# A fused graph GRU: GpSimd's extra work spread out, shift and weight low parts moved to GpSimd, head loads reordered, the last z in halves

### Which function is being tuned?

```python
h = relu(layernorm(x))                      # x: 128 graphs x 128 nodes x 128 features, f32
A = (adj != 0)                              # 128 x 128 x 128, int32
for i in range(3):
    m = einsum('bnd,de->bne', h, weight[i])
    aggr = einsum('bst,bsd->btd', A, m)
    gi = aggr @ w_ih.T + b_ih
    gh = h @ w_hh.T + b_hh
    r = sigmoid(i_r + h_r)
    z = sigmoid(i_z + h_z)
    n = tanh(i_n + r * h_n)
    h = (1 - z) * n + z * h
out = x + h
```

### Which lines change?

It changes which engine does some of the work and in which order. The shift of the layer norm goes from VectorE to GpSimd (two small products), and so do the low parts of the second and third layers' folded weights; two adjacency casts of the second batch in the head go to VectorE, and the casts and additions left on GpSimd change slots. In the head some loads are issued behind transposes, and aggregation comes ahead of two folds. In the last slot z is made in halves in two PSUM tensors, both resets precede the next-to-last state, and x is added to the second half of z h on GpSimd.

```diff
-SHIFT_AT = (0, 3, 6, 9)
-H32_AT = (6, 7, 10, 14)
+H32_AT = (6, 7, 10, 13)
-POOL_CAST_AT = (None, None, 12, 13)
+POOL_CAST_AT = (None, None, 10, 13)
 SECOND = {
...
-    FIRST_HI_AT: (6, 8, 9, 11), FIRST_LO_AT: (7, 9, 10, 12), H32_AT: (9, 10, 11, 14),
+    FIRST_HI_AT: (6, 8, 9, 11), FIRST_LO_AT: (7, 9, 10, 12), H32_AT: (9, 10, 12, 13),
+    VECTOR_CAST_AT: (8, 11, 9, 12), POOL_CAST_AT: (),
 }
...
+        def half_z(part):
+            return (z_ps if part == 0 else fold_ps)[:, half(part)]
...
             load_adj(0, 1)
+            sp.wait_ge(head_lo, parts_to(0))
+            turn_into_hT(0)
             load_x(0, 3)
             load_adj(0, 2)
+            sp.wait_ge(head_lo, parts_to(1))
+            turn_into_hT(1)
             load_adj(0, 3)
-            for j in range(TILES):
-                sp.wait_ge(head_lo, parts_to(j))
-                turn_into_hT(j)
-                if j < 2:
-                    load_x(1, j)
+            sp.wait_ge(head_lo, parts_to(2))
+            turn_into_hT(2)
+            load_x(1, 0)
+            sp.wait_ge(head_lo, parts_to(3))
+            turn_into_hT(3)
+            load_x(1, 1)
...
-                    pe.wait_ge(adj_ready[TILES - 1], 1)
+                    pe.wait_ge(adj_ready[2], 1)
...
-                    product(z_ps[:, :], whh, hT[:, l, j], 1, last=False)
+                    if final(kind, t):
+                        for part in range(2):
+                            product(half_z(part), whh, hT[:, l, j, :, half(part)], 1, last=False)
+                            product(half_z(part), wgi[:, l], agg[:, :, half(part)], 1, first=False).then_inc(z_made, 1)
+                    else:
+                        product(z_ps[:, :], whh, hT[:, l, j], 1, last=False)
...
             keep_warm(WARM_FOLDED)
+            aggregate(HEAD, 0, 0)
             pe.wait_ge(next_loaded, 16)
             fold(1)
             fold(2)
-            keep_warm(WARM_FOLDED)
-            aggregate(HEAD, 0, 0)
...
-            pe.wait_ge(wlo_ready, 3)
+            pe.wait_ge(next_split, 1)
...
+            agg_hi(0, 0)
             head_first_hi(1)
-            agg_hi(0, 0)
             wgi_hi(0)
...
             head_norm(2, 0)
+            head_norm(2, 1)
             act.wait_ge(bias_ready, 2)
             r_sigmoid(0, 0)
-            for q in range(1, QUAD):
-                head_norm(2, q)
+            head_norm(2, 2)
+            head_norm(2, 3)
+            head_first_hi(2)
             agg_hi(0, 1)
             z_sigmoid(0, 0)
-            head_first_hi(2)
             tanh(0, 0)
...
                 if next_to_final(kind, t):
-                    last_reset(b, t + 1, 0)
+                    for part in range(2):
+                        last_reset(b, t + 1, part)
...
                 dve.wait_ge(q_ready, steps_to(b, t) + 1)
-                dve.wait_ge(xt_loaded[j], loads_to(b + t // STEPS))
-                nc.vector.tensor_tensor(half_n(1), x_out[:, j, second], half_n(1), ALU.subtract).then_inc(w_made, 1)
-                dve.wait_ge(w_made, 1)
-                dve.wait_ge(halves_made, 1)
-                nc.vector.tensor_tensor(x_out[:, j, second], p_buf[:, p, second], half_n(1), ALU.add).then_inc(h_ready, 1)
+                dve.wait_ge(p_ready, steps_to(b, t) + 1)
+                nc.vector.tensor_tensor(x_out[:, j, second], p_buf[:, p, second], half_n(1),
+                                        ALU.subtract).then_inc(h_ready, 1)
...
             head_moments(2)
+            agg_lo(0, 0)
             head_first_lo(1)
-            agg_lo(0, 0)
-            split_wgi(0)
-            shifted(0, 2).then_inc(head_shift, 1)
+            split_wgi()
+            head_cast(1)
             head_stats(3)
             head_moments(3)
-            head_cast(1)
...
             reset(0, 0)
-            shifted(0, 3).then_inc(head_shift, 1)
-            head_cast(3)
+            head_first_lo(2)
             agg_lo(0, 1)
-            head_first_lo(2)
+            head_cast(2)
             new_state(HEAD, 0, 0)
...
-            split_wgi(1)
...
-            split_wgi(2)
...
+            def shifted(b, j):
+                nc.gpsimd.tensor_tensor(shift[:, j, :], mean_var[:, j, :, 0], minus_one[:, :],
+                                        ALU.mult).then_inc(mean_negated, 1)
+                pool.wait_ge(rstd_ready, tiles_to(b, j))
+                pool.wait_ge(mean_negated, shifts_to(b, j))
+                nc.gpsimd.tensor_tensor(shift[:, j, :], shift[:, j, :], rstd[:, j, :], ALU.mult).then_inc(shift_ready, 1)
...
+            def split_wgi(l):
+                pool.wait_ge(whi_ready, l + 2)
+                nc.gpsimd.tensor_tensor(wgi[:, l, 1, :], w_fold[:, l - 1, :], wgi[:, l, 0, :],
+                                        ALU.subtract).then_inc(next_split, 1)
...
+                if final(kind, t):
+                    pool.wait_ge(halves_made, 1)
+                    nc.gpsimd.tensor_tensor(p_buf[:, p, half(1)], p_buf[:, p, half(1)], x_out[:, j, half(1)],
+                                            ALU.add).then_inc(p_ready, 1)
...
             inverse_std(0, 0)
-            inverse_std(0, 1)
-            inverse_std(0, 2)
-            head_cast(2)
-            inverse_std(0, 3)
+            for j in (1, 2):
+                inverse_std(0, j)
+                shifted(0, j)
             first_h32(0, 0)
+            inverse_std(0, TILES - 1)
+            shifted(0, TILES - 1)
+            first_h32(0, 1)
             times_state(HEAD, 0, 0)
-            first_h32(0, 1)
+            head_cast(3)
+            first_h32(0, 2)
             times_state(HEAD, 0, 1)
             state_lo(0, 0)
-            first_h32(0, 2)
+            times_state(HEAD, 0, 2)
             state_lo(0, 1)
-            times_state(HEAD, 0, 2)
+            split_wgi(1)
             first_h32(0, 3)
-            for t in range(TILES - 1, FIRST):
+            for t in (3, 4):
+                slot(HEAD, 0, t)
+            split_wgi(2)
+            for t in range(TILES + 1, FIRST):
                 slot(HEAD, 0, t)
```

More of the change, by code:

```diff
@@ L38 @@
 FIRST_LO_AT = (3, 6, 9, 12)
-H32_AT = (6, 7, 10, 14)
+H32_AT = (6, 7, 10, 13)
 VECTOR_CAST_AT = (8, 11, None, None)
-POOL_CAST_AT = (None, None, 12, 13)
+POOL_CAST_AT = (None, None, 10, 13)
 SECOND = {
-    STATS_AT: (2, 4, 5, 7), MOMENTS_AT: (3, 5, 6, 8), SHIFT_AT: (4, 6, 7, 9),
+    STATS_AT: (2, 4, 5, 7), MOMENTS_AT: (3, 5, 6, 8),
     NORM_AT[0]: (4, 6, 7, 9), NORM_AT[1]: (5, 7, 8, 10), NORM_AT[3]: (6, 8, 9, 11),
-    FIRST_HI_AT: (6, 8, 9, 11), FIRST_LO_AT: (7, 9, 10, 12), H32_AT: (9, 10, 11, 14),
+    FIRST_HI_AT: (6, 8, 9, 11), FIRST_LO_AT: (7, 9, 10, 12), H32_AT: (9, 10, 12, 13),
+    VECTOR_CAST_AT: (8, 11, 9, 12), POOL_CAST_AT: (),
 }
@@ L125, in gnn_program @@
         minus_half = sbuf("minus_half", [QUAD])
+        minus_one = sbuf("minus_one", [QUAD])
         eps = sbuf("eps", [QUAD])
@@ L172, in gnn_program @@
         lo_ready, zh_made, p_ready, result_ready = sem("lo_ready"), sem("zh_made"), sem("p_ready"), sem("result_ready")
-        warm_made, relu_made, head_zero, head_shift, head_normed, head_hi, head_lo = (
-            sem("warm_made"), sem("relu_made"), sem("head_zero"), sem("head_shift"), sem("head_normed"),
+        warm_made, relu_made, head_zero, head_normed, head_hi, head_lo = (
+            sem("warm_made"), sem("relu_made"), sem("head_zero"), sem("head_normed"),
             sem("head_hi"), sem("head_lo"))
-        head_mean, head_hidden, fold_copied = sem("head_mean"), sem("head_hidden"), sem("fold_copied")
-        w_made, halves_made = sem("w_made"), sem("halves_made")
+        head_mean, mean_negated, next_split, head_hidden, fold_copied = sem("head_mean"), sem("mean_negated"), sem("next_split"), sem("head_hidden"), sem("fold_copied")
+        halves_made = sem("halves_made")
         block = ctx.enter_context(nc.Block())
@@ L215, in made_to, with shifts_to @@
             return b * TILES + (j + 1 - TILES)
+        def shifts_to(b, j):
+            return b * TILES + j
         def parts_to(j):
@@ L368, in slot @@
                     wait(pe, z_ready, steps_to(b, t - 1))
-                    product(z_ps[:, :], whh, hT[:, l, j], 1, last=False)
+                    if final(kind, t):
[4 more added lines that the diff above has]
+                        product(z_ps[:, :], whh, hT[:, l, j], 1, last=False)
                 if live(kind, t + 1):
                     aggregate(kind, b, t + 1)
-                if live(kind, t):
+                if live(kind, t) and not final(kind, t):
                     product(z_ps[:, :], wgi[:, l], agg, 1, first=False).then_inc(z_made, 1)
@@ L416, in _ @@
             slot(HEAD, 0, TILES - 1)
-            pe.wait_ge(wlo_ready, 3)
+            pe.wait_ge(next_split, 1)
             for t in range(TILES, 2 * TILES - 1):
                 slot(HEAD, 0, t)
-            pe.wait_ge(wlo_ready, 4)
+            pe.wait_ge(next_split, 2)
             for t in range(2 * TILES - 1, FIRST):
@@ L437, in norm @@
                 if q == 0:
```

(79 more changed lines are left out.)

### Where does the old version spend its time?

One profiled execution on the slowest core, in us unless ns is written; L12 is line 12 of the kernel. 1 busy time (PEld: TensorE's weight loads), 2 busy tenths in 40 slices (PEclk: granted clock), 3 DMA queues, 4 the chain that ended last, 5 costly groups with the idle time before them and its releaser, 6 DMA issues.

```text
span 437.6 us, 8225 instructions
## 1 busy us (share of the span) xinstructions
PE 428.1 (98%) x2528; PEld 214.2 (49%) x2528; DVE 344.5 (79%) x738; ACT 344.1 (79%) x621; POOL 334.7 (76%) x309
## 2 busy tenths in 40 slices
PE   8999999999999999999999999999999999999995
PEld 3445444454545555555555454545554545454542
DVE  6888896887978788787887878788797878776665
ACT  6877986888778887788878887788877888776764
POOL 2686699868797887887788787986879778786554
PEclk9999999999999999999999999999999999999999
DMA  8578543694428844387525864268542874345331
GB/s 258 109 170 205 108 115 93 165 221 112 117 73 193 215 98 120 82 213 185 115 76 134 220 149 104 89 167 215 120 120 72 190 208 81 99 96 109 85 74 72
DMA packets 120693, 59.59 MB, mean 136 GB/s; under 512 B 103520, under 2 KB 104544, under 8 KB 120672
## 3 DMA queue, kind: packets, MB, share of 16 engines
q1 hardware_dynamic: 119952, 58.48, 54.7%
q10 hardware_dynamic: 720, 0.86, 0.6%
HBM read 25.76 MB, written 8.39 MB: 78 GB/s over the span
## 4 chain that ended last, share of the span: by engine, by line
PE 87%; DVE 4%; POOL 3%; ACT 2%; DMA 2%; issue 1%; SPq 0%; DVEq 0%; POOLq 0%
PE agg_ps L332 9%; PE n_ps L316 9%; PE r_ps L316 9%; PE r_ps L318 9%; PE r_ps L317 9%; PE z_ps L318 8%; PE z_ps L317 8%; PE z_ps L316 8%; PE n_ps L318 8%; PE n_ps L317 8%; DMA w_raw<-in_packed 1%; POOL p_buf L869 1%; DMA hT<-nat 1%; DVE aggT L653 1%; DVE n_ps L703 1%
## 5 line engine op out<-in xcount | busy, mean ns | idle before, releaser
L869 POOL TENSOR_TENSOR p_buf<-z_buf,h 128x512 f32<-128x512 f32 x96 | 121.3, 1263 | 10.2 <-ACT z_buf L490 9.2
L850 POOL TENSOR_TENSOR hT<-h,hT 128x512 f16<-128x512 f32 x64 | 74.1, 1158 | 62.5 <-ACT hT L501 62.5
L691 DVE SCALAR_TENSOR_TENSOR n_ps<-z_buf,n_ps 128x512 f32<-128x512 f32 x95 | 66.0, 695 | 49.8 <-ACT n_ps L495 49.1
L495 ACT ACTIVATE n_ps<-n_ps,w_raw 128x512 f32<-128x512 f32 x95 | 62.9, 662 | 34.2 <-PE n_ps L318 34.2
L485 ACT ACTIVATE r_buf<-r_ps,bias_rz 128x512 f32<-128x512 f32 x96 | 66.0, 687 | 22.8 <-PE r_ps L318 19.5
L698 DVE TENSOR_TENSOR h<-p_buf,n_ps 128x512 f32<-128x512 f32 x94 | 64.6, 687 | 18.0 <-POOL p_buf L869 15.9
L653 DVE TENSOR_TENSOR aggT<-agg_ps,aggT 128x512 f16<-128x512 f32 x96 | 65.9, 686 | 15.2 <-ACT aggT L481 13.6
L703 DVE SCALAR_TENSOR_TENSOR n_ps<-n_ps,bias_hn,r_buf 128x512 f32<-128x512 f32 x95 | 71.6, 753 | 0.8 <-ACT r_buf L485 0.8
L490 ACT ACTIVATE z_buf<-z_ps,bias_rz 128x512 f32<-128x512 f32 x95 | 65.0, 684 | 1.5
L481 ACT ACTIVATE aggT<-agg_ps 128x512 f16<-128x512 f32 x96 | 56.3, 586 | 8.3 <-PE agg_ps L332 7.6
L332 PEld LDWEIGHTS agg_ps<-adj,nat 128*128 128x128 f16 x768 | 50.9, 98 | 22.7 <-DVE adj L640 0.2
(11 more groups left out here) (103 smaller groups left out, 821.8 us busy)
## 6 DMA issues: line engine op xcount, KB each, us to landing
adj_raw<-in_adj SPq DMA_DIRECT2D x32, 256.0 KB, 3.1
x_out<-in_x_t SPq DMA_DIRECT2D x32, 256.0 KB, 2.9
out<-x_out SPq DMA_DIRECT2D x31, 256.0 KB, 2.2
x_nat<-in_x SPq DMA_DIRECT2D x29, 256.0 KB, 2.9
nat<-hT SPq DMA_TRANSPOSE x64, 3.1
hT<-nat SPq DMA_TRANSPOSE x32, 3.2
x_nat<-in_x ACTq DMA_DIRECT2D x2, 128.0 KB, 2.9
x_nat<-in_x SPq DMA_DIRECT2D x2, 128.0 KB, 2.6
```

What stands on the lines that cost most here:

```text
L691: nc.vector.scalar_tensor_tensor(n_ps[:, p, :], z_buf[:, p, :], 1.0, n_ps[:, p, :], ALU.subtract, ALU.mult).then_inc(q_ready, 1)
L850: nc.gpsimd.tensor_tensor(hT[:, l + 1, j, 1, :], h32[:, l + 1, j, :], hT[:, l + 1, j, 0, :], ALU.subtract).then_inc(lo_ready, 1)
L869: made = nc.gpsimd.tensor_tensor(p_buf[:, p, cols], z_buf[:, p, cols], h32[:, l, j, cols], ALU.mult)
```

### How long did it take before?

| | |
|---|---|
| time, median of 3 runs | 439.43 us (438.54 to 439.96) |
| profiled execution: its own time, its span | 439.43 us, 437.6 us |
| TensorE busy | 428.1 us (98%) |
| VectorE, ScalarE, GpSimd busy | 344.5, 344.1, 334.7 us (79%, 79%, 76%) |
| chain that ended last | TensorE 87%, VectorE 4%, GpSimd 3%, ScalarE 2%, DMA 2% |
| DMA in the first of 40 slices | 258 GB/s, 16 DMA engines busy in tenths: 8 |

### What was predicted before the run?

TensorE was taken to bound the kernel, busy for 428.1 of 437.6 us. Gains of 0.9 + 1.0 + 0.7 = 2.6 us would turn 439.4 into 436.8 us, within 435.2 to 438.8.

### Faster or slower?

The kernel now needs 1.1% less time.

The changed kernel takes 434.78 us (434.62 to 435.32) against 439.26 us (438.54 to 440.13) for the kernel before, a ratio of 0.9893 with a 95% interval of 0.9875 to 0.9911: 4.5 us faster. The profiled execution took 434.77 us, with a span of 432.9 us. TensorE is busy for 424.8 us of it.

A forecast was written before the change was run, and what follows sets the result against it.

The forecast's parts named there:

- 0.9 at the start: Start of the kernel: earlier first gate products and shorter second waits on transposes and on the reset, 0.9 us gained.
- 1.0 for one wait near 76 us: Near 76 us: TensorE's 1.0 us wait for the reset goes, with GpSimd's 1.94 us cast moved to VectorE.
- 0.7 at the end: End: second half reset moved ahead, z in halves, one of two 0.42 us operations on GpSimd; 0.7 us gained in all.
- the smoother GpSimd order and the moved shift: Later batches: no TensorE wait of the kind near 76 us, so both were counted as worth nothing there.
- the reset at 44.6 us: Counted in the start's 0.9 us: the second wait on the reset, 0.5 us, should shrink.
- the 1 us forecast: Start: first gate products about 1 us earlier, with three 256 KB loads behind the transpose and aggregation ahead of two folds.
- strongest way to a slower kernel: First slots: GpSimd's cast and two weight splits delay the first states' transposes, losing 3.7 us: 442.4 us; slower overall 0.07.
- The loss that the prediction did count: Start: VectorE casts a third adjacency tile before the next hidden product may start, losing part of the gain; no separate size.
- The last tanh: End: with the second half reset moved ahead and z in halves, it ends some 0.6 us earlier.

### Why was the prediction wrong?

The prediction gave 2.6 us in three terms, 0.9 at the start, 1.0 for one wait near 76 us and 0.7 at the end, so 436.8 us with 435.2 as the low end. Measured were 434.78 us against 439.26, a gain of 4.5 us.

**The main cause of the gain** is the middle of the span: TensorE, which needs 4.33 us for a slot (one layer of one tile), no longer waits for VectorE, mostly for its reset (r times the hidden part), at two slots also for the low part of the aggregate. That is 3.2 of the 4.72 us by which the two traces differ, where the prediction had 1.0 and, in its 0.9 for the start, part of one more wait. Three parts of the change make it, each told apart by a run:

- GpSimd's additions and casts, spread so that behind the first slots, which are laid out by hand, at most one extra piece lies between two z h (GpSimd's products of the gate z and the state): 1.21 us at slot 15 and 0.61 us over five later batches. With only these slots put into the kernel before (438.38 us against 439.42), TensorE gained 1.2 us and 0.12 us per batch in the same places, and lost 0.22 us at slot 12; undone in the changed kernel together with the shift (437.45 us), they cost 1.21 us and 0.11 us per batch. Both runs also move two casts of the second batch between the engines, so which of the two frees slot 15, the new slots or the casts on VectorE, is not told apart.
- The layer norm's shift on GpSimd: 0.74 us at slots 10 and 12. Put back on VectorE alone (436.23 us) it cost 0.9 us at those slots.
- The later weights' low parts on GpSimd, with ScalarE's high part two slots earlier: 0.65 us at slot 8. With both put back (435.78 us) TensorE lost 0.65 us there; which of the two it takes was not tried. VectorE had sat idle for 1.36 us for that high part, in front of a new state and a reset.

**The steps that failed.** The prediction said that near 76 us lay "the one long wait", and that in later batches "the smoother GpSimd order and the moved shift are worth nothing". The wait near 76 us was mis-sized little: 1.21 us where 1.0 was counted. But it was not the only one. The waits of TensorE listed 0.5 us more for the reset, at 44.6 us, which the prediction placed in the start; it belonged to the weights' low part. And smaller waits are not listed at all, since a matmul is drawn 0.38 us long where the next may start after 0.22: gaps of 0.11 us in each later batch, and those of 0.16 to 0.28 us ahead of slots 10 and 12, show only in the spacing of the matmuls, or in a slot's length of 4.46, 4.60 or 4.81 us where others take 4.33. GpSimd's order in later batches, put at nothing, gave 0.61 us. The shift is indeed worth nothing there, but gave 0.74 us ahead of 76 us, which no term held. In the prediction's own terms, the start with the reset at 44.6 us gave 0.68 + 0.65 = 1.33 us against 0.9, the rest of the middle 2.56 against 1.0, and the end 0.83 against 0.7. Reading slot lengths before would have shown 2.6 us of steps from slot 8 to slot 15 and 0.12 us in each later batch.

**The shift was not free either way.** The prediction did not ask what the shift costs GpSimd. With the shift on GpSimd and the old slots of its additions and casts the kernel took 442.92 us, worse than before; with the shift on VectorE and the old slots 437.45 us. In the first of the two, an addition and the reciprocal deviation with the shift made 5.50 us between two z h where a slot has 4.33, and TensorE lost 0.67 us there; before, the same place took 4.75 us and cost it nothing. With the shift on VectorE the new slots are worth 1.2 us by the medians (437.45 against 436.23; the steps in the two traces make 1.6), and with it on GpSimd some 8 us (442.92 against 434.78): the two parts have to come together.

**The start** gave 0.68 us by the two traces where 0.9 was counted together with the reset at 44.6 us, and part of it may be luck. In three runs that left the first slots as changed and altered only later ones, slot 4 began at 29.00, 29.10 and 29.47 us, against 28.58 in the changed kernel's trace; with the old start it began at 29.26 and 29.11. The first weights took 3.5 us to land in the changed kernel's trace, 5.1 in that of the kernel before and 5.2 to 6.1 in those three. So what the new start is worth is not settled. The medians, 4.48 us apart, leave some 0.4 us for it beside the 3.2 us of the middle and 0.83 of the end (an estimate). In the two traces the first gate products came 1.19 us earlier (12.33 against 13.52), close to the 1 us forecast, and at slot 3 TensorE led by 1.35 us. Slot 4 gave 0.67 of it back: its aggregation needs the first state's transpose, which was issued only 1.0 us earlier than before (24.11 against 25.12) and took 4.42 us, so TensorE waited 0.50 us. The prediction's strongest way to a slower kernel, that GpSimd's cast and the weights' low parts delay the first states by 3.7 us, did not come: in front of the z h on that chain GpSimd sat idle for 0.28 us, waiting for z. The loss that the prediction did count, VectorE's third cast ahead of a product of the state, came as 0.44 us. How much of the start comes from the loads behind the transposes is not settled: with the loads ahead again the kernel took 435.77 us (435.30 to 437.40), an interval that touches that of the change (434.62 to 435.32), and the first aggregation starts at 9.23 to 9.91 us from trace to trace without any change of the start.

**The end** gave 0.83 us where 0.7 was counted. The last tanh ended 0.60 us earlier, as forecast, and the shorter sequence behind it gave 0.23 us instead of 0.1. From the last r sigmoid to the last store it took 4.04 to 4.05 us in all six traces with the new last slot and 4.88 in both with the old one. What the halves of z, the earlier reset and GpSimd's addition each give of it was not tried by a run.

### What carries over to other kernels?

Where one engine sets the pace, compare the lengths of its periods instead of trusting its listed idle time; where periods hold the same work, every one longer than the shortest hides a wait, whether or not a row names it. Count what an off-path engine has to do between two of its deadlines, not its busy share: GpSimd, busy for 76% of the span before, held TensorE up where the pieces between two z h were too long: an addition and a reciprocal deviation (4.75 us from z h to z h) cost nothing, a reciprocal deviation and a cast (5.66 us) 0.12 us, and all three (6.76 us) 1.21 us. Before moving work onto such an engine, make room in its order first, and time the move together with the room.

### What did the runs show of the hardware?

In the kernel before, the shift, a VectorE operation on 128 x 4 elements with both inputs in SBUF, took 0.152 us at best and up to 1.200 us, 0.603 us in the mean of 31. All 15 that took over 0.9 us ended within 0.02 us of the end of a GpSimd operation that had started before them (one ran from 58.84 to 60.00 us beside a GpSimd product from 58.72 to 59.99). VectorE's new state and resets, which have PSUM inputs, stayed at 0.69 and 0.75 us beside the same GpSimd work. The Trainium skill, "SBUF — State Buffer", section "Who interferes with whom", says that a VectorE instruction with two SBUF inputs contends with a GpSimd instruction that reads SBUF. For the ports that the two engines share it speaks of an exclusive lock, and of the order of issue as what decides who blocks. The trace agrees, by the starts at 58.72 and 58.84 and the two ends at 60.0 us.

In the run with the loads ahead of the transposes TensorE sat idle for 2.74 us near the start, and its granted clock was 0.50 from 8 to 14 us, when it was 1.00 over the same time in the changed kernel; the two passes of the first fold took 1.65 us, against 0.81 in the changed kernel.
